# Four key buffers and postponed place searches in the neighbour search of a graph network

### What does this kernel compute?

```python
z = leaky_relu(_lap_mul(A, x) @ W1 + b1, negative_slope=0.1)
sq = jnp.sum(z * z, axis=-1)
d2 = jnp.maximum(sq[:, None] + sq[None, :] - 2.0 * (z @ z.T), 0.0)
S = jnp.exp(-jnp.sqrt(d2 + 1e-10) / (2.0 * sigma))
S = jnp.where(ranks < k, S, 0.0)      # k = 4: the four nearest nodes of each node
A2 = S + A
out = _lap_mul(A2, x) @ W2 + b2       # d * (A2 @ (d * x)), d = 1/sqrt(row sums of A2)
```

### Which lines change?

The key buffers become four: the two old ones and the space of `Gb_flat` and `f2_bc`, both no longer in use. ScalarE copies a tile when the places of the tile four before it are found. In the last group, the last four tiles' places are searched after the distances of the group. The distances wait for the maxima and not for the places. The last stream waits for 63 of the 64 key copies. GpSimd waits for all the places ahead of the gathers of the last eight row tiles.

```diff
+KB = 4
-        keys = [Q[:, 6144:10240], Q[:, 10240:14336]]
+        keys = [Q[:, 6144:10240], Q[:, 10240:14336], Gb_flat, f2_bc[:, :]]
...
-            pe.wait_ge(key_ok, 2 * NT)
+            pe.wait_ge(key_ok, 2 * NT - 1)
...
             def copy_keys(r, u, first=False):
                 if not first:
-                    act.wait_ge(i8_ok, r - 1)
+                    act.wait_ge(i8_ok, r - (KB - 1))
...
-                    copy_keys(r, k % 2, first=isinstance(r, int) and r < 2)
+                    copy_keys(r, k % KB, first=isinstance(r, int) and r < KB)
...
-            with dve.Fori(0, NG) as g:
-                for k in range(GT):
-                    r, u = g * GT + k, k % 2
-                    hold(dve, (key_ok, 2 * r + 2))
-                    nc.vector.max(kval[:, k, :], keys[u]).then_inc(v8_ok, 1)
-                    hold(dve, (v8_ok, r + 1))
-                    nc.vector.max_index(kidx_g[:, k, :], kval[:, k, :], keys[u]).then_inc(i8_ok, 1)
+            def largest(r, k):
+                hold(dve, (key_ok, 2 * r + 2))
+                nc.vector.max(kval[:, k, :], keys[k % KB]).then_inc(v8_ok, 1)
+
+            def places(r, k):
+                hold(dve, (v8_ok, r + 1))
+                nc.vector.max_index(kidx_g[:, k, :], kval[:, k, :], keys[k % KB]).then_inc(i8_ok, 1)
+
+            def keep_places(g):
                 hold(dve, (i8_ok, g * GT + GT))
                 nc.vector.tensor_copy(kidx[:, bass.ds(g * GT, GT), :], kidx_g).then_inc(top_ok, 1)
 
-                hold(dve, (top_ok, g + 1), (s4_ok, g))
+            def distances(g):
+                hold(dve, (v8_ok, g * GT + GT), (s4_ok, g))
...
+            with dve.Fori(0, NG - 1) as g:
+                for k in range(GT):
+                    largest(g * GT + k, k)
+                    places(g * GT + k, k)
+                keep_places(g)
+                distances(g)
+            for k in range(GT):
+                largest(NT - GT + k, k)
+                if k < GT - KB:
+                    places(NT - GT + k, k)
+            distances(NG - 1)
+            for k in range(GT - KB, GT):
+                places(NT - GT + k, k)
+            keep_places(NG - 1)
+
+            dve.wait_ge(top_ok, NG)
...
             for r in range(NT):
                 u = r % GB
+                if r == NT - GT:
+                    pool.wait_ge(top_ok, NG)
```

### What did one profiled run look like?

The page is one execution under the profiler, slowest core; times in us unless marked ns, Lnnn a source line. Parts: engine busy times, 40 slices in busy tenths (PEclk is TensorE's granted clock), DMA queues, the critical chain, the costliest instruction groups (busy, mean ns, idle before and its releaser), DMA issues.

```text
span 1925.4 us, 16307 instructions
## 1 busy us (share of the span) xinstructions
PE 1694.9 (88%) x5636; PEld 947.7 (49%) x5636; DVE 1321.7 (69%) x1259; ACT 1011.3 (53%) x809; POOL 300.1 (16%) x235
## 2 busy tenths in 40 slices
PE   4988999888874859888878899999899999989998
PEld 2534444444432448777767864444444444334443
DVE  4688666787876699999999912122279999933322
ACT  1588776877896677988888830000044544410000
POOL 1000000000200211111111103000001011037770
PEclk8989999999987889988999899999999999999999
DMA  9588777776662134334434349888700000069994
GB/s 307 184 273 318 240 241 260 262 262 230 218 227 89 44 131 173 139 137 144 173 132 180 137 161 313 283 279 270 233 0 0 11 0 11 11 223 359 357 366 145
DMA packets 158569, 362.06 MB, mean 188 GB/s; under 512 B 8481, under 2 KB 17569, under 8 KB 154289
## 3 DMA queue, kind: packets, MB, share of 16 engines
q1 hardware_dynamic: 112466, 276.86, 41.8%
q10 hardware_dynamic: 40176, 69.74, 10.7%
q0 software_dynamic: 5872, 14.75, 2.3%
HBM read 355.01 MB, written 6.31 MB: 188 GB/s over the span
## 4 chain that ended last, share of the span: by engine, by line
PE 51%; DVE 19%; ACT 14%; issue 13%; DMA 1%; POOL 1%; ACTq 1%; DVEq 0%; POOLq 0%
PE ps L434 22%; PE ps L421 9%; DVE work L1195 7%; PE ps L408 7%; ACT adj_ring L784 4%; PE ps L545 4%; PE ps L553 4%; DVE work_small L1012 2%; DVE work L1197 2%; ACT work_small L780 2%; ACT work L794 2%; DVE work L1043 2%; ACT work L738 2%; ACT work L780 1%; DVE adj_ring L1118 1%
## 5 line engine op out<-in xcount | busy, mean ns | idle before, releaser
L631 PE MATMUL ps<-work 128*128 128x512 f32 x512 | 267.4, 604 | 10.7 <-ACT work L862 4.8
L408 PE MATMUL ps<-adj_ring,table_a 128*128 128x512 f32 x512 | 241.3, 619 | 4.1 <-DMA adj_ring<-in_adjT 4.1
L434 PE MATMUL ps<-adj_ring,table_a 128*128 128x512 f32 x512 | 224.8, 600 | 7.0 <-ACT table_a L875 5.0
L553 PE MATMUL ps<-work,table_a 128*128 128x256 f32 x1024 | 227.9, 381 | 2.9 <-ACT table_a L706 2.9
L434 PE MATMUL ps<-adj_ring,table_b 128*128 128x512 f32 x512 | 223.5, 593 | 1.6 <-POOL work L1295 1.6
L545 PE MATMUL ps<-ident,adj_ring 128*128 128x128 f32 x1024 | 148.5, 307 | 78.8 <-ACT adj_ring L784 44.3
L553 PEld LDWEIGHTS ps<-work,table_a 128*128 128x128 f32 x1024 | 193.4, 191 | 28.5 <-ACT table_a L706 3.1
L421 PE MATMUL ps<-work,table_b 128*128 128x512 f32 x432 | 204.5, 623 | 1.4 <-DVE table_b L1025 1.4
L862 ACT ACTIVATE work<-ps 128x2048 f32<-128x2048 f32 x64 | 119.6, 1877 | 159.2 <-DVE work L1197 111.1
L545 PEld LDWEIGHTS ps<-ident,adj_ring 128*128 128x128 f32 x1024 | 133.4, 159 | 94.0 <-ACT adj_ring L784 47.0
L1265 POOL TENSOR_TENSOR small<-small,columns 128x4 f32<-128x4 f32 x16 | 56.0, 3501 | 693.8 <-DVE small L994 693.8
(11 more groups left out here) (162 smaller groups left out, 2066.8 us busy)
## 6 DMA issues: line engine op xcount, KB each, us to landing
adj_ring<-in_adjT SPq DMA_DIRECT2D x192, 1024.0 KB, 5.4
adj_ring<-in_adjT ACTq DMA_DIRECT2D x64, 1024.0 KB, 6.4
adj_ring<-in_adj SPq DMA_DIRECT2D x32, 2048.0 KB, 7.7
work<-in_inlT SPq DMA_DIRECT2D x8, 512.0 KB, 9.5
x_feat<-in_x SPq DMA_DIRECT2D x4, 512.0 KB, 7.7
f_bc<-f_row SPq DMA_DIRECT2D x1, 2048.0 KB
table_plain<-h_stage POOLq DMA_DIRECT2D x8, 256.0 KB, 4.0
table_a<-table_plain POOLq DMA_DIRECT2D x1, 2048.0 KB, 13.5
```

The source lines that it names most:

```text
L408: mm = nc.tensor.matmul(bank(0), Ga[:, CT * c + k, :], A[:, n % STREAMS, k * BW:(k + 1) * BW], start=False, stop=c == NC - 1 and k == CT - 1)
L434: mm = nc.tensor.matmul(acc(b), G[:, CT * c + k, :], src(c, k), start=(c == 0 and k == 0), stop=(c == NC - 1 and k == CT - 1))
L553: mm = nc.tensor.matmul(acc(g, h * 256, 256), Ga[:, j, :], src[:, j - NT // 2 * part, :], start=j == 0, stop=j == NT - 1)
L631: nc.tensor.matmul(bank(j), z_st[u], zT[:, j * BW:(j + 1) * BW], start=True, stop=False)
```

### How fast was the old version?

| what | value |
|---|---|
| median of 3 runs | 1926.73 us (1924.85 to 1930.29) |
| profiled execution's own time | 1927.06 us |
| its span in the trace | 1925.4 us |
| busy: TensorE, VectorE, ScalarE, GpSimd | 1694.9, 1321.7, 1011.3, 300.1 us |
| MAX8 (L1195), 32 of them | 141.1 us, 4410 ns each |
| FIND_INDEX8 (L1197), 32 of them | 141.4 us, 4419 ns each |
| copies of the keys (L862), 64 of them | 119.6 us, 1877 ns each; 111.1 us idle for L1197 |
| matmuls of the keys in float32 (L631), 512 instructions | 267.4 us |
| matmuls of the last stream (L434, table_a), 512 instructions | 224.8 us |

### What was expected?

VectorE was taken to pace the neighbour search and delay the last scaled table, with TensorE bounding nearly all after it. The table 18.5 us sooner gave 1926.7 - 18.5 = 1908.2, predicted as 1908 us, range 1904 to 1914.

### Faster or slower?

The edit saved 1.0% of the run time.

| | before | changed |
|---|---|---|
| median of 4 runs | 1925.79 us (1924.6 to 1930.29) | 1906.66 us (1906.4 to 1906.88) |
| ratio, 95% interval | | 0.9896 (0.9879 to 0.9914) |
| span of the profiled execution | 1925.4 us | 1905.1 us |
| first MAX8 starts | 1408.63 us | 1409.57 us |
| from there to the end | 516.8 us | 495.5 us |

The change made the kernel 1.0% faster (the quotient of the two medians is 0.9901, inside the interval). What happens ahead of the neighbour search differs by some microseconds from execution to execution (in the seven traces of this study the first MAX8 starts between 1406.34 and 1409.92 us). So where two traces are compared, times are counted from the first MAX8 as well.

The account below looks back on a forecast made before the run.

Parts of the forecast that it names:

- The table, 18.5 us sooner: Last group of the search: last four maxima run back to back, so the scaled table is ready near 1696, 18.5 us sooner.
- TensorE at its own pace: Neighbour search: with four buffers, 30.5 tiles of 8.6 us end near 1673; the last stream's 48 instructions end near 1694.
- A pause of 2 us or less, and up to 2 us back from the clock: First block of the last stream: TensorE waits 2 us or less for the table; the shorter pause may return up to 2 us.
- The searches hidden behind the table's path: End of the last group: the postponed places end at about 1702, when the first gathers begin, so they cost nothing.
- The DMA queues as the way to a slower end: Last stream beside the gathers: starting sooner, it could starve 3 us in each of eight blocks, net 1932 us; slower 0.03.
- The sum: Whole kernel: 1926.7 - 18.5 = 1908.2 us, perhaps 1906.5 without the clock loss.

### Why was the prediction right?

The time was predicted as 1908 us (1904 to 1914), faster with a chance of 0.92; it came out at 1906.66 us, 0.9896 of the time before (0.9879 to 0.9914). The main cause of the gain is the order of VectorE's work in the last group of row tiles: the last distances are formed ahead of four searches for places, so the last part of the table that the final matrix stream multiplies by is scaled 18.6 us sooner (1695.81 us instead of 1714.42 in the traces). It needs a TensorE that is there as soon, which the four key buffers bring: TensorE has done all that it can do without that part of the table at 1694.51 us. With the four buffers alone and the order of before, the kernel took 1926.68 us, ratio 0.9995 (0.9986 to 1.0005), and TensorE stood idle for 20.14 us. With the new order but TensorE held until the last MAX8 it took 1915.49 us, ratio 0.9935 (0.9919 to 0.9952): about four tenths of the gain was gone by the ratios, 10.2 of 21.2 us by the traces.

**The table, 18.5 us sooner.** Right. The prediction let the last four maxima run back to back and put their four searches for places, some 4.5 us each, behind the distances. In the traces, from the MAX8 of the first of the last four tiles to the end of the distances it is 37.29 us before (1665.11 to 1702.40) and 18.55 us after (1665.25 to 1683.80), 18.7 us less. One thing was not in the sum: each group's distances no longer wait for the copy of the places, and the earlier groups too take 0.3 us less each (from the first MAX8 of the second group to that of the fourth 147.04 us before, 146.43 after), 0.8 us in all. The path from the distances to the scaled table is 12.0 us in both, as was assumed.

**TensorE at its own pace.** Right. The prediction took the first stretch of the search, where TensorE was busy throughout at 8.57 us a tile, for its own pace, and put the end of the keys near 1673 us; it was 1673.92 us with the search begun 0.94 us later. No key matmul waited for a copy any more. The prediction called the wait at the start of the stream one for seven eighths of the last copies; the code waits for 63 of all 64 half-tile copies, and the sum does not depend on it.

**A pause of 2 us or less, and up to 2 us back from the clock.** Right. The pause was 1.45 us, and the 32 instructions behind it took 13.97 us instead of 15.67. The 1908 us forecast left these 1.7 us out; the prediction named them only as a possibility that would give 1906.5. With the 0.8 us above, the traces show some 2.5 us more gain than the forecast added up. The medians show only 1.3 us of it, but the kernel before alone spreads from 1924.60 to 1930.29 us, so how closely they agree is in part luck. The granted clock was 0.57 for the first 4 us behind the 4.98 us pause of the kernel before, and 1.00 behind the 1.45 us pause of the changed one.

**The searches hidden behind the table's path.** Right: the last place was found at 1701.4 us, and the first gather, which waits for the table to be stored, was issued at 1701.59.

**The DMA queues as the way to a slower end.** The prediction's strongest rival was that the stream, started sooner, would wait for its chunks, 3 us in each of eight blocks. It did not come. The busiest stretch moves 358 GB/s in both kernels, a block takes 27.47 us in both, and TensorE waited for no chunk of the last stream. The stream with its refills slid forward as one piece.

**The sum.** Counted from the first MAX8, the stop in the last stream ends 19.5 us sooner (305.9 us before, 286.4 after), and what follows it is 1.7 us shorter (210.8 and 209.1 us): 21.2 us in all. The parts above add up to it: 18.7 for the last four tiles, 0.8 for the copies of places, 1.7 for the clock. The spans differ by 20.3 us, since the search began 0.94 us later in the changed kernel's trace; the medians, over runs whose earlier part varies, by 19.1 us.

What the parts are worth: two searches postponed with the old two buffers gave 11.1 us of the 21.2, at 0.9941 (0.9924 to 0.9957); that kernel had the weaker wait too, and its stream began 2.4 us sooner than before, counted from the first MAX8. With four buffers and only two postponed it was 10.2 us (1915.82 us, ratio 0.9939), with 10.70 us of TensorE idle: more buffers without more of the order bring nothing that shows. They are needed for the second half: a tile's search can be postponed only if its keys stay in a buffer, and TensorE must be ahead to use the earlier table. The weaker wait at the start of the stream (63 of 64 copies) is worth 0.5 us in the changed kernel by the traces, and nothing that the ratios show: with the wait for all 64 put back the kernel took 1907.87 us, at the same ratio, 0.9896 (0.9880 to 0.9913). An expectation made there failed: that the stream would lose 2 us of clock after a 1.97 us pause, as in the kernel before. The clock stayed at 1.00, and TensorE arrived about when the table did.

What bounds it now: TensorE is 1.45 us ahead of the table. So an earlier table alone would gain no more than about 1.7 us here (the stop and the 0.2 us of slower instructions behind it), and an earlier TensorE alone nothing. This is worked out from the trace; no run tried it.

### What carries over to other kernels?

Where one engine's queue holds both work that a long tail waits for and work that only a late consumer reads, put the first kind ahead: the same instructions in another order gave 1%. But look at who else must arrive: more buffers alone were worth nothing, and the early result alone a half to two thirds. To see how much a part of such a change is worth, read the idle time of the engine that meets both ends: 4.98 us before, 20.14 with the buffers alone, none with TensorE held back (behind a start 9 us later), 1.45 with both.

### What did the runs show of the hardware?

**The clock behind a short pause.** The same pause of 1.97 us, at the same place, was followed by a low clock in one kernel and not in another. Busy time by stretch of the kernel before:

```profile
1685.00:1687.00 2.00, 0.05 (x1) 0.00 (x0) 2.00 (x1) 1.92 (x2) 0.00 (x0) 1.00 0.00 0
1687.00:1691.00 4.00, 3.98 (x6) 1.68 (x7) 3.85 (x3) 0.00 (x0) 0.00 (x0) 0.57 0.00 0
```

With all 64 copies waited for in the changed kernel, the pause was 1.97 us too, but the 4 us behind it (1676.10 to 1680.10) had a clock of 1.00. Ahead of the pause TensorE had small gaps in the first case (busy 53.49 of the 56 us up to 1685) and was busy throughout in the second. Such gaps do not decide it alone. In the kernel before, TensorE also waited at the same step of two groups of the search: 1.89 us up to 1566.83, with a clock of 0.64 in the 4 us behind it, and 1.88 us up to 1640.26, with a clock of 1.00 behind it. In the 16.10 us ahead of these two pauses it had been busy for 15.98 and 15.99 us, so it had done the same before both. Neither the length of a pause below 2 us nor these small gaps tell by themselves what follows. Whether the moment at which the pause falls decides, or something earlier, no run here shows. Longer pauses in the stream were followed by the low clock each time: 4.98 us in the kernel before (0.57), 10.70 us with four buffers and two searches postponed (0.54), 20.14 us with the buffers alone (0.50), and 8.84 us with the stream held until the last MAX8 (0.50). That a stretch shows 0.50 to 0.57 and then 1.00 fits two levels, 1.2 and 2.4 GHz. The Trainium skill, "TensorE: Matmul & The Clock Gate", section "What's actually happening", says the same: a clock gate with two states, half and full, set by how busy the engine has recently been; by that rule the trace agrees where the pauses were long.

**MAX8 back to back.** Two MAX8 without a search between them start 4.33 us apart (1673.90 and 1678.23 in the changed kernel), and the four searches behind them 4.39 us apart (1683.84 to 1697.02), while a pair of MAX8 and search takes 8.97 us. So taking them apart saves about 0.25 us a pair. The Trainium skill, "VectorE: DVE Perf Modes", in its section on the TRN2 errata gives 58 cycles and one per element (fewer in a faster mode) at 0.96 GHz for an instruction of VectorE from SBUF to SBUF. Worked out from that, an estimate for 4096 elements is 4.33 us. The trace agrees for the distance from one MAX8 to the next; the busy time of one is 4.41 us.
